# A gated sum over eight heads: half of it moved from VectorE's chain to TensorE's accumulation

**Trace summary.** How to read it: one execution, slowest core, us unless ns; L and a number is a source line. 1 busy time by engine, 2 the same in 40 slices (tenths; PEclk the granted TensorE clock), 3 DMA queues, 4 the chain that set the end, 5 groups by cost and what they waited for, 6 DMA issues and landing times. The chain is left out here.

```text
span 5826.4 us, 64675 instructions
## 1 busy us (share of the span) xinstructions
PE 3266.5 (56%) x11094; PEld 1825.1 (31%) x11094; DVE 3985.3 (68%) x13613; ACT 2272.6 (39%) x4534; POOL 2591.9 (44%) x2150
## 2 busy tenths in 40 slices
PE   4764444444437648668121543332322289999998
PEld 1224434444314424334111432221322223333332
DVE  6988888888737667768545544343544468888888
ACT  2335555555537734435243220002333234444443
POOL 3546666666536625243331628774888800000000
PEclk9985555555557869889555655555555599999999
DMA  2002222222223312222563963334333222121121
GB/s 97 0 20 60 73 70 70 67 74 73 65 61 82 87 43 55 44 49 53 110 171 98 235 131 83 76 76 81 73 81 81 73 71 71 70 72 69 69 72 49
DMA packets 660194, 444.56 MB, mean 76 GB/s; under 512 B 292644, under 2 KB 601999, under 8 KB 659715
## 3 DMA queue, kind: packets, MB, share of 16 engines
q1 hardware_dynamic: 380322, 251.03, 15.2%
q0 software_dynamic: 134272, 121.82, 10.0%
q10 hardware_dynamic: 145475, 70.43, 4.6%
HBM read 236.13 MB, written 210.61 MB: 77 GB/s over the span
## 5 line engine op out<-in xcount | busy, mean ns | idle before, releaser
L1941 PE MATMUL last_ps_z<-k_w,last_at 128*128 128x512 f32 (+1 forms) x1580 | 881.5, 640 | 0.0
L1996 DVE SCALAR_TENSOR_TENSOR last_res<-last_z,last_gate,last_res 128x128 f32<-128x128 f32 x2765 | 774.8, 346 | 46.7 <-issue 4.3
L1964 ACT ACTIVATE last_z<-last_ps_z 128x1024 f32<-128x1024 f32 (+1 forms) x395 | 404.7, 1025 | 664.1 <-PE last_ps_z L1942 664.1
L1916 POOL DMA_DIRECT2D out<-last_res x79 | 42.9, 543 | 1108.6 <-DVEq L1999 1108.6
L743 POOL DMA_INDIRECT gat_g<-gat_out,gat_rec x200 | 252.3, 1262 | 406.3 <-DMA gat_rec<-records_d 321.5
L1848 PE MATMUL first_ps_t<-k_ident,first_row 128*128 128x128 f32 (+1 forms) x395 | 104.3, 429 | 492.1 <-ACTq L1805 492.1
L743 POOL DMA_INDIRECT gat_g<-in_x,gat_rec x200 | 259.2, 1296 | 229.8 <-issue 207.6
L1942 PE MATMUL last_ps_z<-k_b3s,k_onesb 3*128 3x512 bf16 (+1 forms) x790 | 304.2, 385 | 0.0
L1482 POOL DMA_INDIRECT gate_g<-hops_sum,gate_rec x200 | 244.3, 1222 | 124.0 <-DMA gate_rec<-records_d 64.2
L1357 POOL DMA_INDIRECT hop_g<-hop,hop_rec x200 | 250.6, 1253 | 90.2 <-issue 58.0
L398 POOL DMA_INDIRECT first_recinf<-node_info,first_recidx x200 | 256.6, 1283 | 68.8 <-issue 68.5
(11 more groups left out here) (381 smaller groups left out, 9598.4 us busy)
## 6 DMA issues: line engine op xcount, KB each, us to landing
node_rows<-first_row SPq DMA_DIRECT2D x78, 660.0 KB
last_row<-node_rows SPq DMA_DIRECT2D x78, 660.0 KB
first_x<-in_x SPq DMA_DIRECT2D x78, 320.0 KB
out<-last_res POOLq DMA_DIRECT2D x78, 320.0 KB
gat_out<-gat_orow SPq DMA_DIRECT2D x75, 224.0 KB
hop<-hop_orow ACTq DMA_DIRECT2D x50, 224.0 KB
gat_rec<-records_d SPq DMA_DIRECT2D x75, 84.0 KB
rank_keyb_src<-in_src SPq DMA_DIRECT2D x1, 6250.0 KB, 18.3
```

The lines of the kernel that those rows point to most:

```text
L1941: nc.tensor.matmul(ps_z[b][0:q, hs, :], at_[w][:, t, 0:q], K.w3[:, hs, :], start=True, stop=False)
L1964: nc.scalar.activation(z[w][0:q, t], ps_z[b][0:q], ACT.Relu).then_inc(s.zread[b], 1)
L1996: nc.vector.scalar_tensor_tensor(out=res[w][0:q, t, :], in0=z[w][0:q, t, k, :], scalar=gate[w][0:q, t, k:k + 1], in1=before, op0=ALU.mult, ...
```

**Timings so far.**

| what | value |
|---|---|
| time, median of 3 | 5841.17 us (5837.97 to 5845.01) |
| the profiled execution's own time | 5828.02 us |
| its span | 5826.4 us |
| TensorE busy over the span | 56% |
| VectorE busy over the span | 68% |
| ScalarE busy over the span | 39% |
| share of TensorE in the chain that ended last | 19%, nearly all in the last stage |

**Computes.**

```python
coeff = softmax(x @ W_dict + b_dict, axis=-1)      # 8 gates per node
for k in range(8):
    feat = relu(agg_h @ W[k] + b[k])               # 128 x 128 weights per head
    total = total + feat * coeff[:, k, None]
x = x + total
```

**Patch.** Groups become four tiles (512 nodes), in five slots, and the loop is written out for all groups. Heads 0 to 3 go as before: relu on ScalarE into SBUF, then a multiply-add chain on VectorE. Heads 4 to 7 are read out of PSUM already gated: on even tiles by ScalarE, head by head, with the gate as the activation's scale; on odd tiles by one VectorE instruction (max with 0, times gate). TensorE then sums these four by four products with the identity, accumulated in PSUM, and VectorE adds the sum to the chain's result. The bias products of two neighbouring tiles stand together, at the end of the first tile and at the start of the second. SyncE issues loads and stores, and GpSimd has no part.

```diff
+LT = 4
+LSLOTS = 5
+ZB = 3
+LOWH, HIGHH = slice(0, 4), slice(4, 8)
...
 def dense_last(nc, K):
...
-        @block.gpsimd
...
         @block.tensor
         def _(pe):
...
-                    for t in range(GT):
-                        b, before = tile(c, w, t)
-
-                        pe.wait_ge(s.zread[b], before)
-                        for half in (0, 1):
-                            hs = slice(half * 4, half * 4 + 4)
-                            nc.tensor.matmul(ps_z[b][0:q, hs, :], at_[w][:, t, 0:q], K.w3[:, hs, :], start=True, stop=False)
-                            last = nc.tensor.matmul(ps_z[b][0:q, hs, :], K.onesb[0:3, 0:q], K.b3s[:, hs, :],
-                                                    start=False, stop=True)
-                        last.then_inc(s.zdone[b], 1)
+            def bias(b, q, hs, start):
+                return nc.tensor.matmul(ps_z[b][0:q, hs, :], K.onesb[0:3, 0:q], K.b3s[:, hs, :], start=start, stop=not start)
+
+            def heads(b, c, t, q, hs, start):
+                return nc.tensor.matmul(ps_z[b][0:q, hs, :], at_[c % 2][:, t, 0:q], K.w3[:, hs, :], start=start, stop=not start)
+
+            def free(j):
+
+                if j >= ZB:
+                    o = j - ZB
+                    pe.wait_ge(s.s_rlow, o + 1)
+                    if o % 2 == 0:
+                        pe.wait_ge(s.s_ract, 4 * (o // 2) + 4)
+                    else:
+                        pe.wait_ge(s.s_rdve, o // 2 + 1)
+
+            def pair(c, t, q):
+                j = c * LT + t
+                b0, b1 = j % ZB, (j + 1) % ZB
+                free(j)
+                heads(b0, c, t, q, LOWH, True)
+                heads(b0, c, t, q, HIGHH, True)
+                bias(b0, q, LOWH, False).then_inc(s.s_zlow, 1)
+                bias(b0, q, HIGHH, False).then_inc(s.s_zhigh, 1)
+                free(j + 1)
+                bias(b1, q, LOWH, True)
+                bias(b1, q, HIGHH, True)
+                heads(b1, c, t + 1, q, LOWH, False).then_inc(s.s_zlow, 1)
+                heads(b1, c, t + 1, q, HIGHH, False).then_inc(s.s_zhigh, 1)
+
+            for n in range(NG + 2):
+                if n < NG:
+                    c, w, (at, q) = n, n % LSLOTS, groups[n]
...
+                    for t in range(LT):
                         last = nc.tensor.transpose(ps_t[:, t, 0:q], row[w][0:q, t, D:2 * D], K.ident[0:q, 0:q])
                     last.then_inc(s.s_tp, 1)
...
+                if 1 <= n <= NG:
+                    pe.wait_ge(s.s_ct, n)
+                    pair(n - 1, 0, groups[n - 1][1])
+                if n >= 2:
+                    c, (at, q) = n - 2, groups[n - 2]
+                    pe.wait_ge(s.s_ract, 8 * c + 8)
+                    pe.wait_ge(s.s_rdve, 2 * c + 2)
+                    if c:
+                        pe.wait_ge(s.s_fin, c)
+                    for k in range(4):
+                        last = nc.tensor.matmul(ps_a[0:q, :, :], K.ident[0:q, 0:q], zg[c % 2][0:q, k, :, :],
+                                                start=k == 0, stop=k == 3)
+                    last.then_inc(s.s_acc, 1)
+                if 1 <= n <= NG:
+                    pair(n - 1, 2, groups[n - 1][1])
 
         @block.scalar
...
-                        nc.scalar.activation(z[w][0:q, t], ps_z[b][0:q], ACT.Relu).then_inc(s.zread[b], 1)
...
+                        nc.scalar.activation(zc[c % 2][0:q, t], ps_z[j % ZB][0:q, LOWH, :], ACT.Relu).then_inc(s.s_rlow, 1)
+                        if t % 2 == 0:
+                            act.wait_ge(s.s_zhigh, j + 1)
+                            act.wait_ge(s.s_gate, c + 1)
+                            for k in range(4):
+                                nc.scalar.activation(zg[c % 2][0:q, k, t, :], ps_z[j % ZB][0:q, 4 + k, :], ACT.Relu,
+                                                     scale=gate[c % 3][0:q, t, 4 + k:5 + k]).then_inc(s.s_ract, 1)
 
         @block.vector
...
+            def gated(c, t, q):
+
+                j = c * LT + t
+                v.wait_ge(s.s_zhigh, j + 1)
+                nc.vector.scalar_tensor_tensor(out=zg[c % 2][0:q, :, t, :], in0=ps_z[j % ZB][0:q, HIGHH, :], scalar=0.0,
+                                               in1=gate[c % 3][0:q, t, HIGHH].unsqueeze(2).to_broadcast((q, 4, D)),
+                                               op0=ALU.max, op1=ALU.mult).then_inc(s.s_rdve, 1)
...
+                if n >= 2:
+                    head(c, w, q, 3)
+                    v.wait_ge(s.s_acc, c + 1)
+                    nc.vector.tensor_tensor(res[w][0:q], res[w][0:q], ps_a[0:q], ALU.add).then_inc(s.s_fin, 1)
```

More of the change, by code:

```diff
@@ L1873, in _ @@
             steps(pe, K, 4, body)
-def dense_last(nc, K):
[L1879 to L1888, removed]
+LT = 4
@@ new lines, with last_groups, last_rows @@
+LSLOTS = 5
+ZB = 3
+LOWH, HIGHH = slice(0, 4), slice(4, 8)
+def last_groups(K):
+    full, rest = divmod(K.N, LT * D)
+    assert rest % LT == 0
+    return [(c * LT * D, D) for c in range(full)] + ([(full * LT * D, rest // LT)] if rest else [])
+def last_rows(dram, at, q):
+    return dram[at:at + q * LT, :].rearrange("(p t) d -> p t d", t=LT)
+def dense_last(nc, K):
+    groups = last_groups(K)
+    NG = len(groups)
+    names = ["s_tp", "s_ct", "s_mx", "s_exp", "s_gate", "s_zlow", "s_zhigh", "s_rlow", "s_ract", "s_rdve", "s_acc", "s_fin"]
+    with phase(nc, "last", names, ["ld", "st"], LSLOTS) as (block, s):
+        row = [s.sb(f"row{u}", [D, LT, ROW]) for u in range(LSLOTS)]
+        res = [s.sb(f"res{u}", [D, LT, D]) for u in range(LSLOTS)]
+        at_ = [s.sb(f"at{u}", [D, LT, D]) for u in range(2)]
+        zc = [s.sb(f"zc{u}", [D, LT, 4, D]) for u in range(2)]
+        zg = [s.sb(f"zg{u}", [D, 4, LT, D]) for u in range(2)]
+        gate = [s.sb(f"gate{u}", [D, LT, HEADS]) for u in range(3)]
+        sm, rs = s.sb("sm", [D, LT]), s.sb("rs", [D, LT])
+        ps_t, ps_a = s.ps("t", [D, LT, D]), s.ps("a", [D, LT, D])
@@ L1889, in dense_last @@
         ps_z = [s.ps(f"z{n}", [D, HEADS, D]) for n in range(ZB)]
-        def tile(c, w, t):
-            j = w * GT + t
-            return j % ZB, uses(K, c, w) * (DSLOTS * GT // ZB) + j // ZB
         @block.sync
         def _(sp):
[L1898 to L1907, removed]
@@ L1909, in _ @@
-        @block.gpsimd
[L1910 to L1920, removed]
+            for n in range(NG + 3):
+                if n < NG:
+                    c, w, (at, q) = n, n % LSLOTS, groups[n]
+                    if c >= LSLOTS:
+                        sp.wait_ge(s.s_fin, c - LSLOTS + 1)
+                    sp.dma_start(row[w][0:q], last_rows(K.rows, at, q)).then_inc(s.ld[w], 16)
+                if n >= 3:
+                    c, w, (at, q) = n - 3, (n - 3) % LSLOTS, groups[n - 3]
+                    sp.wait_ge(s.s_fin, c + 1)
+                    sp.dma_start(last_rows(K.out, at, q), res[w][0:q]).then_inc(s.st[w], 16)
@@ L1922, in _ @@
+            for u in range(LSLOTS):
+                sp.wait_ge(s.st[u], 16 * len(range(u, NG, LSLOTS)))
         @block.tensor
         def _(pe):
[L1924 to L1928, removed]
-                    for t in range(GT):
+            def bias(b, q, hs, start):
+                return nc.tensor.matmul(ps_z[b][0:q, hs, :], K.onesb[0:3, 0:q], K.b3s[:, hs, :], start=start, stop=not start)
@@ L1930, in body @@
+            for n in range(NG + 2):
+                if n < NG:
+                    c, w, (at, q) = n, n % LSLOTS, groups[n]
+                    pe.wait_ge(s.ld[w], 16 * (c // LSLOTS) + 16)
+                    if c:
+                        pe.wait_ge(s.s_ct, c)
+                    for t in range(LT):
                         last = nc.tensor.transpose(ps_t[:, t, 0:q], row[w][0:q, t, D:2 * D], K.ident[0:q, 0:q])
                     last.then_inc(s.s_tp, 1)
[L1932 to L1935, removed]
-                        b, before = tile(c, w, t)
-                        pe.wait_ge(s.zread[b], before)
-                        for half in (0, 1):
-                            hs = slice(half * 4, half * 4 + 4)
-                            nc.tensor.matmul(ps_z[b][0:q, hs, :], at_[w][:, t, 0:q], K.w3[:, hs, :], start=True, stop=False)
-                            last = nc.tensor.matmul(ps_z[b][0:q, hs, :], K.onesb[0:3, 0:q], K.b3s[:, hs, :],
-                                                    start=False, stop=True)
-                        last.then_inc(s.zdone[b], 1)
@@ L1946, in _ @@
-            steps(pe, K, 1, body)
+                if 1 <= n <= NG:
[5 more added lines that the diff above has]
+                    pe.wait_ge(s.s_rdve, 2 * c + 2)
+                    if c:
+                        pe.wait_ge(s.s_fin, c)
[3 more added lines that the diff above has]
+                    last.then_inc(s.s_acc, 1)
@@ L1948, in _ @@
+                if 1 <= n <= NG:
+                    pair(n - 1, 2, groups[n - 1][1])
         @block.scalar
         def _(act):
-            def body(n, u, stage):
-                if g := stage(0):
```

(68 more changed lines are left out.)

**Estimate beforehand.** TensorE was taken to bound the last stage: products, biases and transposes sum to 13.9 us for 512 rows against 11.45, times 97.7 is 1355 us against about 1120, some 230 more. Forecast: 6060 us, between 5980 and 6130.

**Outcome.** The kernel now needs 2.4% more time.

The kernel takes 5982.50 us (median of 4 runs, 5978.89 to 5987.46) against 5839.57 us before: 142.9 us or 2.4% slower (ratio 1.0244, 95% interval 1.0232 to 1.0257). From the first load of the last stage to the end of the span went 1154.0 us before (4672.42 to 5826.4) and 1297.7 us after (4683.42 to 5981.1), which is 143.7 us more: the measured difference is in this stage.

The account below looks back on a forecast made before the run.

Parts of the forecast that it names:

- What bounds the stage: Last stage: TensorE is busy for the whole of each window and is the limit; VectorE, GpSimd and ScalarE are not.
- the price of TensorE's products: TensorE, last stage: ten float32 products at 0.92 us, two at 1.05, biases at 0.24 and 0.32; 13.9 us for 512 rows.
- What the grouping gives back: TensorE, last stage: grouped products and biases return about 1.4 us of the 3.7 that the sums cost.
- VectorE, ScalarE, PSUM buffers: Last stage, 512 rows: VectorE needs some 8 us, ScalarE some 6; neither becomes the limit, and three PSUM buffers leave room.
- The tail: End of the last stage: 23 us behind TensorE's last product, some 10 us shorter with four heads to add, not eight.
- The strongest way to the other side: TensorE: like products in sequence cost 0.74 us, a bias 0.2; 11.0 us for 512 rows, about 5790 us; faster 0.03.

**Why the prediction was right in its way and too high in its size.**

**The cause.** The kernel got slower because TensorE set the pace of the last stage and was given four float32 products of 128x512 with the identity for every 512 rows, 0.86 us each, 3.44 us together. With three of these four left out and all else of the change kept, the kernel took 5719 us, 251 us less than with the change and 108 us less than before it. With the four products in bf16 and nothing else changed it took 5720 us. TensorE's busy share in the stage is 100% before and after, so nothing of the 3.44 us could hide. The grouping of the bias products, which the change brings too, gave back 1.8 us of it.

**What bounds the stage.** The prediction said that TensorE is the limit, and that VectorE, ScalarE and GpSimd, from which work is taken, do not set the end. That held: VectorE's busy time fell from 171 to 112 us in 200, and the time rose. But it left out how near the second engine was. With the bias products grouped in the kernel before and nothing else changed, the time fell by 24.8 us only; TensorE then idled a tenth of the time and the chain of waits ran through VectorE, which needed 13.95 us for 640 rows where the kernel before took 14.23. So here VectorE has to be relieved before a shorter TensorE pays, and the change bought this relief at a price on TensorE that was higher than the gain.

**The step that was mis-sized** is the price of TensorE's products. The prediction counted ten of the twelve float32 products of 512 rows at 0.92 us and two at 1.05, and the eight biases at 0.24 and 0.32; 0.92 and 0.24 were estimates, since the rows that it was made from show no two whole products of one kind behind each other. Measured, a product costs 0.86 us where it meets no bias and about 0.1 us more for each side on which it meets one (a pair of head products with a bias on one side takes 1.81 to 1.82 us, and not 1.72). The kernel before already showed these steps: 0.95 us between transposes and a bias, 1.05 between two biases, and one step less would have been 0.85. The twelve products of 512 rows took 10.70 us (7.26 and 3.44) instead of 11.3, the eight biases 1.93 instead of 2.08, the transposes 0.44 instead of 0.49: 13.07 instead of 13.87. That 0.8 us, times the 97.7 groups of 512 in 50,000 rows, is the 78 us by which the 6060 us forecast lies above the 5982.5 us measured. So the direction and its reason were right, but some 220 us were forecast for a loss of 143, and the range of 5980 to 6130 us held the result by 2.5 us only. For the kernel before, the 11.45 us that it took for 512 rows were 11.39, which changes little.

**What the grouping gives back.** Forecast were 1.4 us for 512 rows (the forecast's own terms give 1.3: 11.45, less the 13.87 without the four sums of 3.68). With the old order of the bias products put back into the new kernel, and nothing else, it took 174 us more, which is 1.78 us for 512 rows. The trace says 1.8 as well (11.39 before, 9.63 after without the sums).

**VectorE, ScalarE, PSUM buffers.** That none of them would become the limit held: in the steady part no TensorE line has idle time ahead of it. VectorE is busy 7.3 us for 512 rows (56% of 13.07; about 8 were forecast) and ScalarE 5.2 (about 6).

**The tail.** It was to be some 10 us shorter, since four heads are left to add on VectorE and not eight, and it went from 23.2 to 13.6 us behind the last head product. That the size fits is partly luck: VectorE's multiply-adds of the last group ended at 5974.7 us, 2.6 us before the last four sums on TensorE, which took 7.09 us there instead of 3.44 and set the end. With three of the four sums left out, VectorE's chain ended last, and this tail took 11.2 us.

**The strongest way to the other side**, products of one kind shedding far more than 0.1 us (0.74 us each), did not come: the trace has 0.86 us for a product that meets no bias, and none below it.

**What to carry to other kernels.**

Before work is moved off a busy engine, read which engine has no idle time in that very stage; here a sum moved to that engine was paid in full, and a float32 product with the identity cost as much as one with the weights of the same size, 0.86 us. Price it from the distance between starts of like instructions that stand behind each other, and look whether a cheaper type serves: here bf16 sums turn 143 us of loss into 108 us of gain, with rounding of those values. Where two engines are within a few per cent of each other, as here with 14.23 and 13.95 us, a gain on the first ends at the second, so the second one's own need has to be counted with its drains and its gaps without a visible cause.

**What was not expected of the hardware.**

- A block of bias products costs about 0.3 us beyond 0.215 us for each of them, whether it holds one or four: a bias by itself makes a half tile 1.37 us where 0.86 and 0.215 would be 1.08; a block of four takes 0.96 and lengthens the products beside it by 0.1 us each. Four bf16 sums with a 128-row identity, also between float32 products, take 0.86 and lengthen nothing. So it is not the change between float32 and bf16 that costs. The bias products differ in that their weights and their data have three rows and not 128; that this is the reason was not tried by itself.
- The last four sums took 7.09 us instead of 3.44. TensorE had been idle for 2.68 us before them, waiting for VectorE's add of the group before, which reads the same PSUM buffer, and the granted clock of 5970.2 to 5977.3 us was 0.50 (the lower level, 1.2 GHz), against 1.00 in the steady stage. It costs some 3.6 us, once, at the end.
